# Position and affine arithmetic of the later half sequences on GpSimd

### What does this kernel compute?

```python
y = emb[x] + _pos_enc(seq_len, emb.shape[1])[None, :, :]
mean = jnp.mean(y, axis=-1, keepdims=True)
sigma = jnp.std(y, axis=-1, keepdims=True, ddof=1) + EPS
h = alpha * ((y - mean) / sigma + beta)
x = _layernorm(h)                       # input of the recurrence
# K, V, R: projections of x mixed with x of the token before
# _wkv, per token: p = max(pp, U + kt), y = (e1 * aa + e2 * vt) / (e1 * bb + e2)
h = h + einsum(sigmoid(R) * wkv, Wo)
# ... experts (top 2 of 8), attention, experts by capacity
```

### Which lines change?

GpSimd gets the position additions of half sequences 4 to 7, behind its gathers, and then their additions of `beta` and multiplications by `alpha`, each behind ScalarE's standardising (`z_ready`). VectorE keeps the statistics of all half sequences and the whole of 0 to 3. In the loop the division of the second channel half now stands ahead of `affine`, where it stood behind it.

```diff
@@ -157,6 +157,9 @@
         max_ready, arg_ready, exp_ready, relu_ready = (sem("fr_" + x) for x in ("max", "arg", "exp", "relu"))
         denom_ready, log_ready, inverse_ready, gated_ready = (sem("fr_" + x) for x in ("denom", "log", "inverse", "gated"))
         out_ready, added = sem("fr_out"), sem("fr_added")
+        pool_placed, pool_beta, pool_affine = (sem("fr_pool_" + x) for x in ("placed", "beta", "affine"))
+
+        BY_POOL = 4
         block = ctx.enter_context(nc.Block())
 
 
@@ -244,6 +247,27 @@
                     pool.memset(eps[:, :], LN_EPS).then_inc(zeroed, 1)
             pool.wait_ge(zeroed, 2 * C + 6)
             pool.wait_ge(ident_made, 2)
+            pool.wait_ge(pos_in, 16)
+            pool.wait_ge(affine_in, 32)
+
+            def pool_place(q):
+                pool.wait_ge(rows_in[q], 16 * HT)
+                lo = q * HT * D
+                pool.tensor_tensor(h[:, lo:lo + HT * D], h[:, lo:lo + HT * D], pos_sb[:, (q % 2) * HT * D:(q % 2 + 1) * HT * D],
+                                   ALU.add).then_inc(pool_placed, 1)
+
+            def pool_scale(q):
+                pool.wait_ge(z_ready, q + 1)
+                hq = h[:, q * HT * D:(q + 1) * HT * D].rearrange("p (n d) -> p n d", d=D)
+                spread = lambda v: v[:, :].unsqueeze(1).to_broadcast([P, HT, D])
+                pool.tensor_tensor(hq, hq, spread(beta_all), ALU.add).then_inc(pool_beta, 1)
+                pool.wait_ge(pool_beta, q - BY_POOL + 1)
+                pool.tensor_tensor(hq, hq, spread(alpha_all), ALU.mult).then_inc(pool_affine, 1)
+
+            for q in range(BY_POOL, HQ):
+                pool_place(q)
+            for q in range(BY_POOL, HQ):
+                pool_scale(q)
 
         ZEROED = 2 * C + 6
 
@@ -525,9 +549,12 @@
                 dve.wait_ge(ready, q + 1)
 
             def place(q):
-                dve.wait_ge(rows_in[q], 16 * HT)
-                lo = q * HT * D
-                s.step(dve.tensor_tensor(h[:, lo:lo + HT * D], h[:, lo:lo + HT * D], pos_sb[:, (q % 2) * HT * D:(q % 2 + 1) * HT * D], ALU.add))
+                if q >= BY_POOL:
+                    dve.wait_ge(pool_placed, q - BY_POOL + 1)
+                else:
+                    dve.wait_ge(rows_in[q], 16 * HT)
+                    lo = q * HT * D
+                    s.step(dve.tensor_tensor(h[:, lo:lo + HT * D], h[:, lo:lo + HT * D], pos_sb[:, (q % 2) * HT * D:(q % 2 + 1) * HT * D], ALU.add))
                 statistics(q, y_stats, y_mv, y_stat)
 
             def scale_y(q):
@@ -543,11 +570,14 @@
                                          in1=few(rstd, q), op0=ALU.mult, op1=ALU.mult).then_inc(ready, 1)
 
             def affine(q):
-                dve.wait_ge(z_ready, q + 1)
-                hq = h[:, q * HT * D:(q + 1) * HT * D].rearrange("p (n d) -> p n d", d=D)
-                spread = lambda v: v[:, :].unsqueeze(1).to_broadcast([P, HT, D])
-                s.step(dve.tensor_tensor(hq, hq, spread(beta_all), ALU.add))
-                s.step(dve.tensor_tensor(hq, hq, spread(alpha_all), ALU.mult))
+                if q >= BY_POOL:
+                    dve.wait_ge(pool_affine, q - BY_POOL + 1)
+                else:
+                    dve.wait_ge(z_ready, q + 1)
+                    hq = h[:, q * HT * D:(q + 1) * HT * D].rearrange("p (n d) -> p n d", d=D)
+                    spread = lambda v: v[:, :].unsqueeze(1).to_broadcast([P, HT, D])
+                    s.step(dve.tensor_tensor(hq, hq, spread(beta_all), ALU.add))
+                    s.step(dve.tensor_tensor(hq, hq, spread(alpha_all), ALU.mult))
                 statistics(q, h_stats, h_mv, h_stat)
 
             def mix_in(b, m):
@@ -688,11 +718,10 @@
                     scale_y(2 * b + 4)
                     scale_y(2 * b + 5)
                 sums(b, 1)
+                divide(b, 1)
                 if b < B - 2:
                     affine(2 * b + 4)
                     affine(2 * b + 5)
-                divide(b, 1)
-                if b < B - 2:
                     scale_h(2 * b + 4)
                     scale_h(2 * b + 5)
             add_output(B - 1)
```

### What does the profiler show before the change?

The page is one execution under the profiler, slowest core; times in us unless marked ns, Lnnn a source line. Parts: engine busy times, 40 slices in busy tenths (PEclk is TensorE's granted clock), DMA queues, the critical chain, the costliest instruction groups (busy, mean ns, idle before and its releaser), DMA issues. The chain is left out here.

```text
span 1916.3 us, 30102 instructions
## 1 busy us (share of the span) xinstructions
PE 1611.3 (84%) x8558; PEld 899.1 (47%) x8568; DVE 1274.5 (67%) x2523; ACT 1001.5 (52%) x1396; POOL 378.5 (20%) x641
## 2 busy tenths in 40 slices
PE   1867885379999957898999999999999999326997
PEld 1434543369999954452333233233233324216996
DVE  6798979554444444647888888888888863564221
ACT  4444445104444426564777677677677777302442
POOL 7000000005555531001111111111111110001553
PEclk9978788559999989997999999999999999656999
DMA  4000000432222237651322222323322323952332
GB/s 144 3 1 23 0 22 22 148 99 67 71 68 71 69 111 188 148 130 28 59 54 53 54 53 53 54 53 53 53 54 53 57 89 116 194 165 40 108 104 72
DMA packets 89472, 143.82 MB, mean 75 GB/s; under 512 B 23748, under 2 KB 49092, under 8 KB 89188
## 3 DMA queue, kind: packets, MB, share of 16 engines
q1 hardware_dynamic: 71224, 87.61, 20.9%
q0 software_dynamic: 18128, 54.70, 9.2%
HBM read 87.98 MB, written 48.25 MB: 71 GB/s over the span
## 5 line engine op out<-in xcount | busy, mean ns | idle before, releaser
L1939 DVE TENSOR_REDUCE mx<-at_pr 128x2 f32<-128x512 f32 x960 | 608.1, 686 | 89.2 <-PE at_pr L1827 89.0
L1906 ACT ACTIVATE at_ex<-at_pk 128x1024 f32<-128x1024 f32 x512 | 496.5, 1021 | 184.8 <-PE at_pk L1841 180.8
L1827 PE MATMUL at_pr<-at_k,at_q 96*128 96x512 bf16 x960 | 333.6, 388 | 10.5 <-issue 5.9
L1841 PE MATMUL at_pk<-at_q,at_k 108*128 108x512 bf16 x1024 | 306.0, 381 | 0.9 <-ACT at_ex L1906 0.2
L1851 PE MATMUL at_pv<-at_ex,at_v 128*32 128x512 f32 x2048 | 272.9, 605 | 0.6 <-ACT at_ex L1906 0.6
L1034 PE MATMUL x_ph<-x_xt,x_w_now 128*128 128x128 f32 x1760 | 217.7, 278 | 0.0
L1827 PEld LDWEIGHTS at_pr<-at_k,at_q 96*128 96x128 bf16 x960 | 95.2, 99 | 253.1 <-DVE mx L1939 152.5
L1034 PEld LDWEIGHTS x_ph<-x_xt,x_w_now 128*128 128x128 f32 x1760 | 208.8, 195 | 0.1
L1043 PE MATMUL x_py<-l_w_sb,x_hidt 128*128 x880 | 208.1, 379 | 0.0
L1126 ACT ACTIVATE x_w_now<-l_w_sb 128x1024 f32 x110 | 116.1, 1057 | 146.9 <-PEq L48 131.6
L1043 PEld LDWEIGHTS x_py<-l_w_sb,x_hidt 128*128 128x128 f32 x880 | 158.9, 190 | 17.4 <-issue 0.4
(11 more groups left out here) (303 smaller groups left out, 1915.4 us busy)
## 6 DMA issues: line engine op xcount, KB each, us to landing
l_w_sb<-in_L_ffn_W SPq DMA_DIRECT2D x32, 512.0 KB, 9.1
qk_groups<-qk_parts SPq DMA_DIRECT2D x32, 384.0 KB, 4.6
at_q<-qk_groups SPq DMA_DIRECT2D x96, 128.0 KB, 4.2
at_k<-qk_groups SPq DMA_DIRECT2D x96, 128.0 KB, 6.7
c_y<-y POOLq DMA_DIRECT2D x16, 512.0 KB, 5.3
contexts<-at_raw POOLq DMA_DIRECT2D x31, 256.0 KB, 3.0
at_v<-v_all SPq DMA_DIRECT2D x16, 272.0 KB, 8.2
xn<-xn_out SPq DMA_DIRECT2D x8, 512.0 KB, 2.9
```

Source lines behind the costliest of these rows:

```text
L1827: pe.matmul(ps_r[:, r * CHUNK:(r + 1) * CHUNK], qs[u][0:QROWS, j * S + t * P:j * S + (t + 1) * P], ks[u][0:QROWS, j * S + half * CHUNK:j * ...
L1841: last = pe.matmul(ps_k[:, j * CHUNK:(j + 1) * CHUNK], ks[u][:, j * S + kt * P:j * S + (kt + 1) * P], qs[u][:, j * S + half * CHUNK:j * S ...
L1906: act.activation(ex[:, at:at + 2 * CHUNK], ps_k[:, pair * 2 * CHUNK:(pair + 1) * 2 * CHUNK], ACT.Exp).then_inc(exp_done, 1)
L1939: dve.tensor_reduce(mx[:, to:to + 2], ps_r[:, r * CHUNK:(r + 1) * CHUNK] .rearrange("p (k c) -> p k c", c=KEYS), AX_X, ALU.max).then_inc(m ...
```

### What were the times without the change?

| what | before |
|---|---|
| time, median of 3 runs (lowest to highest) | 1918.85 us (1917.54 to 1923.99) |
| time of the profiled execution | 1917.98 us |
| its span | 1916.3 us |
| busy: TensorE, VectorE, ScalarE, GpSimd | 1611.3, 1274.5, 1001.5, 378.5 us |
| VectorE busy in 100 to 125 us and 175 to 200 us | 24.45 of 25 us, each |
| GpSimd busy in 50 to 400 us | 0 us |
| TensorE's granted clock in 100 to 125 us and 175 to 200 us, share of full speed | 0.73, 0.64 |

### What happened to the run time?

| what | before | after |
|---|---|---|
| time, median of 8 runs (lowest to highest) | 1918.96 us (1915.45 to 1923.99) | 1910.45 us (1906.76 to 1914.87) |
| time of the profiled execution, its span | 1917.98, 1916.3 us | 1907.15, 1905.5 us |
| busy: TensorE, VectorE, ScalarE, GpSimd | 1611.3, 1274.5, 1001.5, 378.5 us | 1609.2, 1280.2, 1001.5, 416.6 us |

What follows compares the result with a forecast made beforehand. VectorE was taken to set the pace; 10 us over two batches gave 1909 us undisturbed, holding cut this to 4.5 us, 1914.5, and early additions could make it 1917.5. Likeliest 1915 us, range 1907 to 1922.

Steps and rivals of the forecast that it cites:

- the position additions: First two batches: two additions per batch taken from VectorE bring the next recurrence forward by 2.5 us.
- a change within 0.3%: Whole kernel: time within 0.3% of before, chance 0.48; slower had 0.13.
- a faster kernel: Whole kernel: faster by over 0.3%, chance 0.39.
- holding: VectorE's sums beside GpSimd's scaling: each of four operations holds VectorE for its length, estimated 2.3 us; chance 0.6.
- a wait for the inverse: In front of the moved division: six microseconds become idle, against which 9 us of holding go.
- the change without any hold: First two batches, GpSimd disturbing nobody: about 5 us per batch, twice that 10 us, giving 1909 us.
- division was to start 2 us earlier with holding: Second channel half's division: starts only 2 us earlier if VectorE is held, 5.5 us earlier if not.
- GpSimd's operation: GpSimd's two-input operation: estimated 2.3 us, dearer per element than two memsets of 128x512 at 2.1 us.
- the early position additions: Beside VectorE's first affine work: could cost up to 3 us more, giving 1917.5 us.
- TensorE was to pace the next mixing: After gating: TensorE takes up the gated values about 5 us earlier and paces the next mixing.

### Why was the prediction right, and which terms were off?

The main cause of the measured gain is the four position additions that left VectorE: they lay on its path and their run on GpSimd cost nothing there. The stretch from the mixing of the next sequence's tokens to the scan of this sequence's second channel half, where these additions stood, fell from 11.7 to 9.2 us in each of the two batches, 5.0 us in all. The affine operations, eight of the twelve moved, together with the earlier division brought 1.4 us in the next stretch, from that scan to the gating operation behind the division. The whole was 8.5 us (interval 5.9 to 11.9), and 6.4 of it are these two terms. This ranking is read from the path, in one execution of each kernel. The times do not give it: with the additions alone moved the kernel was 2.3 us faster (from 5.0 faster to 0.6 slower), with the affine work and the order alone 3.3 us (0.2 to 6.3).

- The prediction gave the position additions 2.5 us per batch; the traces show 2.51. With the additions alone moved, the path from the first batch's mixing through both batches was 5.0 us shorter.
- It gave a change within 0.3% a chance of 0.48 and a faster kernel 0.39. The measured 0.47% lies in the second, which it held less likely; its likeliest time of 1915 us lay 4.5 us above the measured one.
- It gave holding a chance of 0.6: a GpSimd operation that stops VectorE's sums for its length. That is what happened. Operations of 1.22 us took 3.2, eight microseconds more per batch, more than the five that the four affine operations had cost VectorE itself.
- It said that the hold would be paid mostly from a wait for the inverse. With beta and alpha left out on both engines VectorE did wait 6.58 us there, and the path from scan to gating was only 1.5 and 2.1 us shorter than with the change. Of the eight microseconds about two were lost.
- It put the change without any hold at 10 us. With beta and alpha left out, mixing to scan and scan to gating are together 10.0 us shorter than before in the two batches, and the time was 11.9 us (8.8 to 14.9) less.
- Mis-sized: division was to start 2 us earlier with holding; it started 3.2 us earlier, at 126.81 instead of 130.05. GpSimd's operation was put at 2.3 us; it ended 2.2 us after the VectorE operation that it waited for, and each cost VectorE 2.0.
- Mis-sized: the early position additions were to cost up to 3 us. They held VectorE for 4.4 us between 50 and 63 us, and cost nothing: the first division started at 82.08 as against 82.09, since VectorE used to idle 2.23, 1.54 and 3.40 us in that stretch. The prediction left those waits out. This term is one reason why the likeliest time was put at 1915 us, above the measured 1910.45.
- Missed: TensorE was to pace the next mixing, so that what division gained would arrive there. In the first batch it did. In the second VectorE set the pace, busy for 35.15 of the 36.27 us from gating to mixing, because the moved division leaves the statistics behind the gating: the next scan comes 5.6 us after gating instead of 1.4.
- Left out: TensorE's clock. The matmuls that follow the gating took 4.78 and 7.00 us before, 5.76 and 3.74 after. The stretch from gating to the next mixing gained 1.1 us in the profiled pair, and another 3 us between the two spans arose in later stages that the change does not touch; no term stood for either. Over the profiled kernels that stretch took between 37.4 and 40.2 us with division behind the affine step, and between 36.3 and 39.1 with division ahead of it and the scaling off VectorE. Whether the change favours one level of the clock there the runs do not settle.

The order is what made the affine part pay at all. With both parts on GpSimd but division behind the statistics the kernel was 3.6 us slower than before (0.6 to 6.7): scan to gating took 34.9 us, where it took 31.2 with the change and 31.9 before. With the order alone, and all arithmetic on VectorE, the next scan started 6 us later and the path was 3.8 us longer (one execution). The hold needs a wait to hide in, and the earlier division needs the affine work off VectorE.

### What carries over to other kernels?

Price an operation moved from VectorE to GpSimd by what it does to the VectorE operations that run beside it, not by GpSimd's idle time: here each one cost VectorE 2.0 us where it had saved 1.22. It pays where GpSimd runs beside something that waits or that it does not hold: the early additions fell into idle time, and the scaling into the wait for the inverse once division had been moved ahead. When work leaves an engine, look at which wait then stands bare on it, and put there what the other engine will hold up.

### What did the runs show of the hardware?

- VectorE's `tensor_scalar` minimum has one SBUF input and takes 0.69 us for 128x1024 alone; beside GpSimd it took 2.72, held like the two-input operations. The batch-norm statistics, one input as well, kept 1.41 us for four of 128x256 while GpSimd ran its position additions (at 55.11, with the change).
- GpSimd's two-input float32 operation on 128x1024 shows 2.51 us where VectorE's operation ends 0.4 us after its start (110.34, 110.71), and 3.2 to 3.3 where the two alternate, twice and more VectorE's 1.22.
